# Time mix of a four-layer decoder: mixing moved to ScalarE and GpSimd, side work placed by a table of steps

## The edit

A table TIMES gives each side item its step. Products of four matmuls are cut into two halves in two steps. The mixing `(bank + stack) * sx + xa`, before on VectorE (bias and multiply) and GpSimd (add), becomes a ScalarE activation with the bias, then a multiply and an add on GpSimd, tile by tile. Its matmul uses 32 rows of weights in place of 128. The product k * r * bonus moves from VectorE to GpSimd, with the bonus folded into the summing matrix. The kv banks go from three to four, VectorE's side banks from two to one, and the replication is issued two steps ahead in place of one. The diff, cut to its core:

```diff
-    w2 = sb("w2", [P, MIX, D])
+    w2 = sb("w2", [P, 2, D])
...
-    RING, KV = 2, 3
-    KV_SLOT = [0, 1, 2] * 20 + [0, 1, 0, 2]
-    KV_BACK = [next(d for d in range(1, STEPS) if KV_SLOT[i - d] == KV_SLOT[i]) for i in range(STEPS)]
-    dve_bank = [ps(f"dve_bank{i}", [P, T]) for i in range(RING)]
+    RING, KV = 2, 4
+    dve_bank = ps("dve_bank", [P, T])
...
-    LN = ["lmean", "lvar", "lrec0", "lrec1", "lscale", "sx", "lin", "lora"]
-    FRONT = LN + ["mixw", "mixv", "dec", "v", "mixk", "mixr", "mixg", "k", "r", "w"]
+    MIX_OF = {f: [f"mix{f}{t}" for t in range(FT)] for f in MIXES}
+    LN = ["lmean-", "lmean", "lvar-", "lvar", "lrec0", "lrec1", "lscale0", "lscale1", "sx", "lin0", "lin1",
+          "lora0-", "lora0", "lora1-", "lora1"]
+    FRONT = LN + MIX_OF["w"] + MIX_OF["v"] + ["dec-", "dec", "v-", "v"] + MIX_OF["k"] + MIX_OF["r"] + MIX_OF["g"] + [
+        "k-", "k", "r-", "r", "w"]
+    AFTER = ["k-", "k", "v-", "v", "r-", "r", "w"]
     GROUP_NORM = ["att", "gmean", "gvar", "grec0", "grec1", "gscale", "out0", "out1", "out2", "out3"]
-    DVE_USES = {"bonus": 1, "gmean": 1, "lmean": 1, **{f"out{i}": 1 for i in range(FT)}, **{"mix" + f: FT for f in MIXES}}
-    ACT_USES = {"gvar": 1, "lvar": 1, "lora": 2, "dec": 1, **{f: 1 for f in "kvrwg"}}
+    DVE_USES = {"bonus": 1, "gmean": 1, "lmean": 1, **{f"out{i}": 1 for i in range(FT)}}
+    ACT_USES = {"gvar": 1, "lvar": 1, "lora0": 1, "lora1": 1, "dec": 1, **{f: 1 for f in "kvrwg"},
+                **{name: 1 for f in MIXES for name in MIX_OF[f]}}
+    TIMES = [
+        [["r-"], ["r"], ["k-"], ["k", "att"], ["rku", "w"], ["gmean"], ["bonus", "v-"], ["v"],
+         ["gvar", "mixg0"], ["grec0", "mixg1", "mixg2"], ["grec1", "mixg3"], ["gscale"], ["g-"], ["g", "out0"],
+         ["out1", "out2"], ["out3"]],
+        [["lmean-"], ["lmean"], ["k-"], ["k", "att"], ["rku", "w", "lvar-"], ["lvar", "gmean"], ["bonus", "v-"], ["v"],
+         ["gvar", "r-"], ["r", "grec0"], ["grec1"], ["gscale", "g-"], ["g", "lrec0"], ["out0", "lrec1"],
+         ["out1", "out2", "lscale0"], ["out3", "lscale1"]],
+        [["r-", "sx"], ["r"], ["k-", "lin0"], ["k", "att", "lin1"], ["rku", "w"], ["gmean", "lora0-"],
+         ["lora0", "bonus"], ["v-"], ["v", "gvar"], ["lora1-", "grec0"], ["lora1", "grec1"], ["gscale", "g-"],
+         ["g", "mixw0"], ["out0", "mixw1", "mixw2"], ["out1", "out2", "mixw3"], ["out3", "mixv0", "mixv1"]],
+        [["mixv2", "mixv3"], ["mixk0", "mixk1"], ["mixk2", "mixk3"], ["att", "mixr0", "mixr1"],
+         ["rku", "mixr2", "mixr3"], ["gmean", "dec-"], ["dec", "bonus"], ["v-"], ["v", "gvar"], ["grec0", "k-"],
+         ["grec1", "k"], ["gscale", "g-"], ["g", "w"], ["out0", "r-"], ["r", "out1"], ["out2", "out3"]],
+    ]
 
     def extras(ft, j, first=False, last=False):
 
-        names = {2: ["rku"] if first else ["att", "rku"], 5: ["bonus"], 12: ["g"]}.get(j, [])
-        if not first:
-            names = names + {5: ["gmean"], 8: ["gvar"], 9: ["grec0"], 10: ["grec1"], 11: ["gscale"],
-                             13: ["out0", "out1"], 14: ["out2"], 15: ["out3"]}.get(j, [])
-        if ft < FT - 1:
-            names = names + {1: ["k"], 6: ["v"], 8: ["r"], 10: ["w"]}.get(j, [])
-        if not last:
-            names = names + {
-                1: {3: ["lmean"], 7: ["lvar"], 13: ["lrec0"], 14: ["lrec1"], 15: ["lscale"]},
-                2: {2: ["sx"], 4: ["lin"], 9: ["lora"]},
-                3: {1: ["mixw"], 3: ["mixv"], 6: ["dec"], 7: ["mixk"], 8: ["v"], 10: ["mixr"], 11: ["k"], 13: ["mixg"],
-                    14: ["r"], 15: ["w"]}}.get(ft, {}).get(j, [])
-        return names
+        dropped = GROUP_NORM * first + FRONT * (first or last) if ft in (0, FT - 1) else FRONT * last
+        kept = AFTER if ft < FT - 1 else []
+        return [name for name in TIMES[ft][j] if name not in dropped or name in kept]
...
     def _(pe):
-        n_dve, n_act, base = [0], [0], [0, 0]
+        n_dve, n_act, base, opened = [0], [0], [0, 0], {}
 
         def dve_take():
 
             n = n_dve[0]
             n_dve[0] += 1
-            pe.wait_ge(dve_free, base[0] + max(n + 1, RING))
-            return dve_bank[n % RING]
+            pe.wait_ge(dve_free, base[0] + n + 1)
+            return dve_bank
 
         def act_take():
             n = n_act[0]
...
             pe.wait_ge(act_free, base[1] + max(n + 1, RING))
             return act_bank[n % RING]
 
-        def product(bank, weights, rows, m=P):
-
-            for kt in range(FT):
+        def product(name, take, weights, rows, m=P):
+
+            full = name[-1] != "-"
+            bank = opened.pop(name) if full else take()
+            if not full:
+                opened[name[:-1]] = bank
+            for kt in range(FT)[FT // 2:] if full else range(FT)[:FT // 2]:
                 mm = nc.tensor.matmul(bank[0:m, :], weights[:, kt], rows[:, kt], start=kt == 0, stop=kt == FT - 1)
             return mm
 
         def replicate(b, ft, j):
             if j == 0:
                 pe.wait_ge(v_stacked, (b * FT + ft + 1) * 16 + 16)
-            wait(pe, scan_done, (b * FT + ft) * RS + j - KV_BACK[ft * RS + j] + 1)
-            nc.tensor.matmul(kv_bank[KV_SLOT[ft * RS + j]][:], rep[:, j % 4, :], v_st[:, ft % 2, j // 4, :], start=True, stop=True)\
+            wait(pe, scan_done, (b * FT + ft) * RS + j - KV + 1)
+            nc.tensor.matmul(kv_bank[j % KV][:], rep[:, j % 4, :], v_st[:, ft % 2, j // 4, :], start=True, stop=True)\
                 .then_inc(kv_full, 1)
...
+                pe.wait_ge(summed, FT)
+                nc.tensor.matmul(dve_take()[:], bonus_sum[:, ft], bonus[:], start=True, stop=True).then_inc(dve_full, 1)
...
             if name[:3] == "mix":
-                f = STREAM[name[3]]
+                f, t = STREAM[name[3]], int(name[4])
+                rows = slice(f % 4 * DM, f % 4 * DM + DM)
                 pe.wait_ge(lora_done, b + 1)
-                for t in range(FT):
-                    nc.tensor.matmul(dve_take()[:], w2[:, f, t * P:(t + 1) * P], lora[f // 4][:], start=True, stop=True)\
-                        .then_inc(dve_full, 1)
-            if name == "dec":
-                pe.wait_ge(mixed, (b * MIX + 1) * 2)
-                product(act_take(), d1, u, DD).then_inc(act_full, 1)
+                nc.tensor.matmul(act_take()[:], w2[rows, f // 4, t * P:(t + 1) * P], lora[f // 4][rows, :],
+                                 start=True, stop=True).then_inc(act_full, 1)
...
-                if j < RS - 1:
-                    replicate(b, ft, j + 1)
+                if j < RS - 2:
+                    replicate(b, ft, j + 2)
...
+                if j >= RS - 2 and not (last and ft == FT - 1):
+                    replicate(*after(b, ft), j + 2 - RS)
...
-            if name == "rku":
-                dve.wait_ge(made["k"], n + 1)
-                dve.wait_ge(made["r"], n + 1)
-                dve.wait_ge(att_done, n + 2)
-                nc.vector.scalar_tensor_tensor(out=bonus[:], in0=k[:, ft % 2], scalar=c("bonus", ft), in1=r[:, ft % 2],
-                                               op0=ALU.mult, op1=ALU.mult).then_inc(rku_done, 1)
...
-            if name[:3] == "mix":
-                f = name[3]
-                dst = u if f == "w" else streams[f]
-                if f == "w":
-                    dve.wait_ge(lora_done, b + 1)
-                else:
-                    wait(dve, made[f], b * FT)
-                for t in range(FT):
-                    nc.vector.scalar_tensor_tensor(out=dst[:, t], in0=full()[:], scalar=c(f"mix{STREAM[f]}", t),
-                                                   in1=sx[:, t], op0=ALU.add, op1=ALU.mult).then_inc(dve_free, 1)
-                freed()
-                dve.sem_inc(scaled, 1)
...
+            if name == "lin1":
+                dve.wait_ge(loaded_late, LATE)
+                for ft in range(FT):
+                    nc.vector.tensor_scalar(bonus_sum[:, ft], v_rest[:, 0:P], c("bonus", ft), None, ALU.mult)\
+                        .then_inc(summed, 1)
...
+                f, t = name[3], int(name[4])
+                dst = u if f == "w" else streams[f]
+                if f == "g" and t == 0:
+                    act.wait_ge(rep_done, 1)
+                nc.scalar.activation(dst[:, t], full()[:], ACT.Identity, bias=c(f"mix{STREAM[f]}", t)).then_inc(act_free, 1)
+                freed(scaled)
...
-        def mix(b, f, half):
-
+        def mix(b, f, t):
+
+            n = (b * MIX + MIXES.index(f)) * FT + t
             dst = u if f == "w" else streams[f]
-            t = slice(half * FT // 2, (half + 1) * FT // 2)
-            pool.wait_ge(scaled, b * MIX + MIXES.index(f) + 1)
+            pool.wait_ge(scaled, n + 1)
+            nc.gpsimd.tensor_tensor(dst[:, t], dst[:, t], sx[:, t], ALU.mult).then_inc(shifted, 1)
+            pool.wait_ge(shifted, n + 1)
             nc.gpsimd.tensor_tensor(dst[:, t], dst[:, t], xa[:, t, 1:T + 1], ALU.add).then_inc(mixed, 1)
 
-        def split(b, ft, last=False):
```

(166 more changed lines are left out.)

3 lines of the change are left out of this document (1 added, 2 removed).

## The program it belongs to

```python
xa = _ln(x, ln1_w, ln1_b)
sx = jnp.concatenate([state[:, 1:2] - xa[:, :1], xa[:, :-1] - xa[:, 1:]], axis=1)
xxx = jnp.tanh((xa + sx * maa_x) @ maa_w1).reshape(b, l, 5, DM)
xxx = jnp.einsum('blfd,fde->blfe', xxx, maa_w2)
xm = xa[:, :, None] + sx[:, :, None] * (maa_stack + xxx)
xk, xw, xv, xr, xg = (xm[:, :, j] for j in range(5))
w = jnp.exp(-jnp.exp(time_decay + jnp.tanh(xw @ td_w1) @ td_w2))
r, k, v = xr @ Wr.T, xk @ Wk.T, xv @ Wv.T      # by heads of 16
g = jax.nn.silu(xg @ Wg.T)
def step(s, rkvw):
    a = k_t[..., :, None] * v_t[..., None, :]
    out = jnp.einsum('bhi,bhij->bhj', r_t, u * a + s)
    return a + w_t[..., :, None] * s, out
...
x1 = x + (groupnorm(out) * gn_w + gn_b) * g @ Wo.T
```

## The kernel as it stood

| | before |
|---|---|
| median of the runs | 4927.68 us |
| the profiled execution, its span | 4932.09 us, 4930.4 us |
| busy: PE, DVE, ACT, POOL | 3985.6, 3336.2, 1511.0, 1754.0 us |
| scan on DVE (L397), each layer | x256, mean 1269 ns, 324.9 us |
| outer product on DVE (L388), each layer | x256, mean 683 ns, 173.5 us |
| states times r on POOL (L663), each layer | x256, mean 1300 ns, 332.2 us |
| first and last scan start, L1 | 1467.3 and 2301.3 us |
| first and last scan start, L3 | 3842.9 and 4677.0 us |

### Profiler output for the unedited kernel

One profiled execution on the slowest core, in us unless ns is written; L12 is line 12 of the kernel. 1 busy time (PEld: TensorE's weight loads), 2 busy tenths in 40 slices (PEclk: granted clock), 3 DMA queues, 4 the chain that ended last, 5 costly groups with the idle time before them and its releaser, 6 DMA issues. The chain is left out here.

```text
span 4930.4 us, 53834 instructions
## 1 busy us (share of the span) xinstructions
PE 3985.6 (81%) x16610; PEld 1794.6 (36%) x16610; DVE 3336.2 (68%) x4187; ACT 1511.0 (31%) x2168; POOL 1754.0 (36%) x1151
## 2 busy tenths in 40 slices
PE   6998989689977778776765998988986777777668
PEld 2333333267732222221542333333332222222236
DVE  4767676343248888887655777676773888888854
ACT  1323332321112222221312545454452222222232
POOL 1655665510024545453530000000000554545544
PEclk8999999899989999998887999999998998999879
DMA  3111111100020000001033231313201000000000
GB/s 125 50 36 62 34 50 37 69 13 0 1 77 23 16 15 15 15 23 52 17 118 56 54 77 40 74 29 82 50 12 70 23 15 19 19 15 15 15 35 26
DMA packets 73979, 193.96 MB, mean 39 GB/s; under 512 B 11888, under 2 KB 34160, under 8 KB 67440
## 3 DMA queue, kind: packets, MB, share of 16 engines
q1 hardware_dynamic: 69680, 165.57, 12.1%
q0 software_dynamic: 4032, 25.17, 1.5%
HBM read 147.05 MB, written 42.99 MB: 39 GB/s over the span
## 5 line engine op out<-in xcount | busy, mean ns | idle before, releaser
L2356 DVE TENSOR_REDUCE gq_mx<-gq_dve_bank 128x1 f32<-128x512 f32 x1024 | 658.6, 686 | 137.2 <-PE gq_dve_bank L2136 103.1
L2531 ACT ACTIVATE gq_probs<-gq_score 128x1024 f32<-128x1024 f32 x512 | 506.6, 1023 | 507.2 <-PE gq_score L2154 504.7
L1530 POOL TENSOR_TENSOR at_total<-at_total,at_probs 128x1024 f32<-128x1024 f32 x192 | 449.6, 2375 | 68.6 <-ACT at_probs L1490 68.6
L663 POOL TENSOR_TENSOR L1tm_states<-L1tm_states,L1tm_r 128x512 f32<-128x512 f32 x256 | 332.2, 1300 | 324.4 <-DVE L1tm_states L397 323.4
L663 POOL TENSOR_TENSOR L3tm_states<-L3tm_states,L3tm_r 128x512 f32<-128x512 f32 x256 | 332.2, 1300 | 324.3 <-DVE L3tm_states L397 323.2
L1490 ACT ACTIVATE at_probs<-at_score 128x1024 f32<-128x1024 f32 x256 | 250.8, 1022 | 589.6 <-PE at_score L1202 539.3
L2136 PE MATMUL gq_dve_bank<-gq_k_st,gq_q_st 48*128 48x512 f32 x1024 | 258.0, 500 | 125.9 <-DVE gq_mx L2356 98.2
L1371 DVE TENSOR_REDUCE at_mx<-at_dve_bank 128x1 f32<-128x512 f32 x512 | 316.2, 682 | 46.9 <-PE at_dve_bank L1185 44.9
L397 DVE TENSOR_TENSOR_SCAN L3tm_states<-L3tm_w,L3tm_states,L3tm_kv_bank 128x512 f32<-128x512 f32 x256 | 324.9, 1269 | 4.0 <-ACT L3tm_w L568 3.9
L397 DVE TENSOR_TENSOR_SCAN L1tm_states<-L1tm_w,L1tm_states,L1tm_kv_bank 128x512 f32<-128x512 f32 x256 | 324.8, 1269 | 4.0 <-ACT L1tm_w L568 3.9
L2040 POOL CAST gq_q_hi<-gq_qf 128x512 fp32r<-128x512 f32 x16 | 9.8, 610 | 820.1 <-DVEq L2343 820.1
(11 more groups left out here) (402 smaller groups left out, 7933.0 us busy)
## 6 DMA issues: line engine op xcount, KB each, us to landing
at_k_st<-k_parts SPq DMA_DIRECT2D x48, 256.0 KB, 4.5
gq_q_st<-q_parts SPq DMA_DIRECT2D x96, 128.0 KB, 4.3
at_ctxT<-context SPq DMA_DIRECT2D x4, 2048.0 KB, 7.4
k_parts<-at_k_part SPq DMA_DIRECT2D x16, 512.0 KB, 2.6
L1tm_v_st<-v_parts SPq DMA_DIRECT2D x16, 512.0 KB, 3.4
L1cm_mask_b<-L_mask SPq DMA_DIRECT2D x4, 2048.0 KB, 7.2
gq_ctxT<-context POOLq DMA_DIRECT2D x4, 2048.0 KB, 9.5
gq_mask<-L_mask POOLq DMA_DIRECT2D x16, 512.0 KB, 5.3
```

Source lines behind the costliest of these rows:

```text
L663: nc.gpsimd.tensor_tensor(at, at, r[:, ft % 2], ALU.mult).then_inc(rs_done, 1)
L1530: nc.gpsimd.tensor_tensor(heads, probs[unit][:] if kt == 1 else heads, probs[i % 4][:], ALU.add)\
L2356: nc.vector.tensor_reduce(mx[:, h, qt, half:half + 1], full(base)[:], AX_X, ALU.max).then_inc(dve_free, 1)
L2531: nc.scalar.activation(probs[i % 4][:], score[unit][:], ACT.Exp).then_inc(score_free, 1)
```

## On the chip

New time over old: 1.0054, so slower.

The kernel after takes 4954.5 us (median of 6 runs, 4952.3 to 4966.7) against 4928.1 before on the same chip: a ratio of 1.0054, 95% interval 1.0039 to 1.0068. It is slower by 0.5%, where 4765 us was forecast.

A forecast was written before the change was run, and what follows sets the result against it. VectorE's list was taken as the bound (190.2 of 226.5 us a round). Three rounds' 90 us plus 12, less 18 in the prologue, gave about 84 us a layer, 168 for two: 4760, predicted as 4765 us, from 4690 to 4860.

The forecast's parts named there:

- A net gain of 30 us in each of three rounds and 12 us in the last four tiles: Steps of a layer: 43 us won a round less 5 and 8; three rounds give 90 us, the other four tiles 12.
- The last four tiles were taken to be without mixing: Last four tiles of a layer: said to run without mixing and to gain 12 us.
- VectorE's list gets shorter: VectorE per round: mixing takes 15 us off it, with 8 us of bank waits, and the bonus product 5 us.
- Halved products and a replication two steps ahead: VectorE's waits ahead of outer products: about 15 of 20.7 us a round go.
- One side bank costs 5 us a round: Output products: one bank exposes a wait of about 1.5 us a tile, 5 us given back a round.
- GpSimd's longer list costs 8 us a round: Border of tiles 2 and 3: 39 us on GpSimd against some 27 elsewhere; lag of three steps hides part, 8 us lost.
- TensorE's work was taken to be unchanged: TensorE in a round: given as busy 171.7 us; the sum has no term for a change in its work.
- The prologue loses 18 us: Before the first scan: mixing runs serially, four streams at 10 us instead of 4.3, 18 us lost.
- The rival named beside the prediction: Every mixing tile: GpSimd falls behind, TensorE and VectorE wait for state multiplies, prologue longer; 4970 us, chance of slower 0.10.

## Afterwards

### Why the prediction was wrong

The main cause: the change added two costs, and where they meet either of them alone is enough to hold the kernel up. The forecast had the first of them at nothing and the second far too low. TensorE mixes with 32-row matmuls, and its clock falls to half there; GpSimd has a second instruction for every mixing tile. These are the two loads spoken of below. With the mixing matmuls over 128 rows again the kernel took 4942.8 us instead of 4954.5, with GpSimd's multiply left out 4882.8, and with both 4747.9: 12 and 72 us apart, 207 together. At the border of tiles 2 and 3, where 16 of a round's 20 mixing tiles lie, these two tiles take 113.0 us in the kernel after, 113.0 with the 128 rows alone, 115.8 without the multiply alone, and 92.9 with both. The prologue, from its first mixing product to the first scan, takes 57.9, 60.3, 49.9 and 36.8 us in the same order, and 38.4 before the change. In L1 both alterations together shorten the stretch from first to last scan by 77.7 us and the prologue by 21.1, in L3 by 83.9 and 21.1: 204 of the 207 us.

Point by point:

- A net gain of 30 us in each of three rounds and 12 us in the last four tiles was forecast for a layer. In L1 the rounds won 9.3, 3.6 and 3.5 us and the last four tiles nothing. With the matmuls at 128 rows and the multiply left out they win 29.6, 29.6, 29.0 and 5.8 us. The forecast without its 8 us for GpSimd would be 38 us a round, so the gain was put too high as well; that 4747.9 us lies near the 4765 forecast is luck, as that kernel has no multiply at all.
- The last four tiles were taken to be without mixing. They are not: the table of steps puts the mixing of stream g into tile 0, also in the last batch. There it takes 51.2 us instead of 44.3 from first scan to first scan, and eats the 6.9 us that the other three tiles win.
- VectorE's list gets shorter. Right: in a round its busy time fell from 190 to 171 us, where 20 us were forecast.
- Halved products and a replication two steps ahead would take about 15 of the 20.7 us that VectorE waited for replicated rows. It is 12.5 us after, so 8 were won; without the two loads it is 3.4, so 17. The mechanism works, and the loads hid half of it.
- One side bank costs 5 us a round. Low: in the kernel freed of both loads the waits before the output products are 10.2 us a round, 2.0 before the change, so 8. What the forecast left out is the end of a layer: after the last scan the four output products follow each other through the one bank, and from the last scan to the end 29.9 us pass instead of 22.8, 14 us for the two layers. With two side banks and three kv banks again that stretch took 22.2 us, but the whole kernel 5009.5 us, 55 more.
- GpSimd's longer list costs 8 us a round. This step failed in size. Its load was foreseen well: 39 us of mixing with the state multiplies on top; in the kernel after it mixes from 1837.9 to 1889.6 us, 51.8 us with eight state multiplies and one bonus product in between. What was underrated is how little of it the lag of three steps hides. Reductions wait for state multiplies, which stand in the same in-order list behind mixing tiles, and TensorE and VectorE stand behind the reductions: with the matmuls at 128 rows TensorE waited 14.7 us in one piece for a state multiply and VectorE 22.5 us behind it. With the matmuls at 128 rows the multiply costs 20.1 us in tiles 2 and 3 (113.0 against 92.9) and 5.4 in tile 0 (56.1 against 50.7, where the output products wait for the last mixing of g): 25 us a round instead of 8, and 195 us of the whole (4942.8 against 4747.9).
- TensorE's work was taken to be unchanged. This step was not in the sum at all, and it failed: that the matmuls read 32 rows of weights in place of 128 stood in the diff. In the mixing the granted clock fell to 0.50, 1.2 GHz, for some 40 us in which TensorE hardly paused, and sixteen mixing products took 28.6 us instead of the 15.3 that they take over 128 rows. With the multiply already out, it costs 14.7 us in tile 2 (59.2 against 44.6), 8.2 in tile 3 (56.6 against 48.3) and 13.1 in the prologue (49.9 against 36.8), and 135 us of the whole (4882.8 against 4747.9); the other two rounds of L1 lost 21.8 and 12.5 us by it. That the rows do it, and not the new order of work, the kernel before shows: with nothing altered but these matmuls it went from 4929.5 to 4988.8 us, and its prologue from 38.4 us at a clock of 1.00 to 50.1 at 0.69. The Trainium skill, page "TensorE: Matmul & The Clock Gate", section "Why this matters for your kernels", puts a single matmul over 32 rows at the time of one over 128; that holds here while the clock stays up (one product took 1.1 us just before it fell, 1.0 over 128 rows), and not over the stretch, where the clock went to half and a product to 1.9 us.
- The prologue loses 18 us. The size is right, the reason only half: from 38.4 to 57.9 us, 19.5. The prediction's own figures, four streams at 10 us instead of 4.3, give 22.8 and not 18, and with the matmuls at 128 rows the multiply costs 23.4 (60.3 against 36.8). In the kernel after, the low clock holds the same stretch up too: without the multiply it still takes 49.9 us.
- The rival named beside the prediction, TensorE waiting for state multiplies that GpSimd brings late, VectorE with it, and a time of 4970 us, is in part what the kernel shows with its mixing matmuls at 128 rows: the long wait is there, once a round, at 4942.8 us. As the kernel after runs, the low clock hides this wait behind a TensorE that is late itself. The chance of this rival, with all other ways to the slower side, was put at 0.10.

On GpSimd against VectorE for such work, the Trainium skill, page "GPSIMD Engine Reference", section "Elementwise — side-by-side cycle accounting", gives a factor of about 2 for adding two tensors. The trace agrees: its multiply of 128x512 takes 1.27 us, VectorE's outer product of this size 0.68, a factor of 1.9.

```profile
L649 POOL TENSOR_TENSOR L1tm_streamr<-L1tm_streamr,L1tm_sx 128x512 f32<-128x512 f32 x4 | 5.1, 1266 | 0.0
```

That each of the two loads is a cause is shown by the runs. The multiply was left out in them and not moved elsewhere, so 4747.9 us is the time with a multiply that costs nothing, and its output is not that of the reference. How much of the 55 us lost with two side banks and three kv banks is due to either of the two numbers stays open.

### What to carry to other kernels

When work moves from the busiest engine to others, add up each receiving engine's list over the very steps where the work lands, and ask what else in that list others wait for: here a state multiply behind 12 mixing tiles held TensorE up for 14.7 us. When taking one of two suspects away changes little, take both away before dropping either: here 12 and 72 us apart were 207 together. Fewer rows saved no time in any kernel here; look at the granted clock of the stretch before and after. And cut a stretch at its own first and last instruction: the first matmul of L1's time mix came anywhere from 1386.4 to 1396.1 us in these kernels.

### What the runs showed of the hardware

Matmuls over 32 rows, issued back to back for tens of us, went with a granted clock of 0.50; the same instructions in the same places over 128 rows had 1.00 in 8 us without a pause and 0.96 over the tile, whose clock had been 0.72. In the kernel before, the 128 rows were 96 rows of zeros and 32 of weights, and its clock was 1.00 over the 38.4 us of mixing and projections ahead of the first scan; with these matmuls cut to the 32 rows it was 0.69 over the same work, which then took 50.1 us. Rows of zeros in the weights served as well. TensorE did not have to be idle for its clock to fall; in the stretch at 0.50 it was busy 7.5 to 8.0 of every 8 us. It fell in a wait too: with the matmuls at 128 rows it was 0.50 in 8 us in which TensorE stood still for GpSimd.
